# Routing slots summed to whole numbers, and half of a sequence's routing moved into the next body of the attention pipeline

### Which function is being tuned?

```python
logits = hn2 @ gate_w + gate_b                    # layer 0
idx = jnp.argmax(logits, axis=-1)
y = jnp.einsum('etf,efh->eth', mid, w2) + b2[:, None, :]
moe = y[idx, jnp.arange(hn2.shape[0])]
...
probs = jax.nn.softmax(logits, axis=-1)           # layer 1
top_v, top_i = jax.lax.top_k(probs, K)            # K = 2
routed = jnp.einsum('te,etd->td', gates, out_e).reshape(b, s, d)
```

### What does the change do?

The sum over the experts writes the whole number at once, so that the cast and its buffer are gone. The placing, the sum and (in layer 1) the gates of a sequence move from steps 6 and 7 of body `i-6` to step 1 of the body after it, behind that step's maximum. The scatter on GpSimd moves with them: it is now the first thing that GpSimd does in the next body, while the names are still written in the body before and wait for a scatter three sequences back instead of one. The rows of a new sequence wait for the scatter three sequences back instead of two. Each phase gets one more body at its end, in which only the last sequence's slots and scatter remain.

```diff
-        self.choice_parts, self.slot_parts = (7, 5) if layer else (3, 4)
+        self.choice_parts, self.slot_parts = (7, 4) if layer else (3, 3)
...
+        if begun(b - self.deep):
+            dve.wait_ge(*self.sent(b - self.deep))
         if begun(b - 2):
-            dve.wait_ge(*self.sent(b - 2))
             if self.layer:
                 dve.wait_ge(self.shared_out.sem, self.shared_out.after(b - 2))
...
             for k in range(self.k):
-                ins = nc.vector.reduce_sum(self.slot[:, :, k], self.placed[:, k, :, :], AX)
+                with nc.allow_low_precision(reason="one whole number and zeros are added"):
+                    ins = nc.vector.reduce_sum(self.idx[:, r, :, k], self.placed[:, k, :, :], AX)
             ch.step(ins)
...
         if part == self.slot_parts - 1:
-            ch.step(nc.vector.tensor_copy(self.idx[:, r, :, 0:self.k], self.slot[:, :, 0:self.k]))
             ch.end()
...
-        bodies = range(-1, items + 6)
+        bodies = range(-1, items + 7)
...
             for i in bodies:
+                if routed(i - 7):
+                    routed(i - 7).scatter(nc, pool, (i - 7) % SEQS, (i - 7) % DEEP)
                 if routed(i - 5):
                     routed(i - 5).rsqrt(nc, pool, (i - 5) % SEQS)
...
                 if routed(i - 6):
-                    routed(i - 6).name_rows(nc, pool, (i - 6) % SEQS, (i - 6) % DEEP, 1)
-                    routed(i - 6).scatter(nc, pool, (i - 6) % SEQS, (i - 6) % DEEP)
+                    routed(i - 6).name_rows(nc, pool, (i - 6) % SEQS, (i - 6) % DEEP, DEEP)
...
+                    if u == 1:
+                        take_slots(i - 7, 1, 2, 3)
                     if u == 2:
                         choices(i - 6, 0)
...
                         take_slots(i - 6, 0)
                         if alive(i - 4):
                             divide_out(i - 4)
-                        take_slots(i - 6, 1)
-                    if u == 7:
-                        take_slots(i - 6, 2, 3, 4)
```

More of the change, by code:

```diff
@@ L441, in __init__ @@
         self.others = ph.sb("others", [P, 2, E])
-        self.place, self.slot = ph.sb("place", [P, 2, E]), ph.sb("slot", [P, 2, 2])
+        self.place = ph.sb("place", [P, 2, E])
         self.placed, self.at_next = ph.sb("placed", [P, 2, 2, E]), ph.sb("at_next", [P, 2, E])
         self.over_sum, self.ex_next = ph.sb("over_sum", [P, 2]), ph.sb("ex_next", [P, 2])
-        self.choice_parts, self.slot_parts = (7, 5) if layer else (3, 4)
+        self.choice_parts, self.slot_parts = (7, 4) if layer else (3, 3)
         self.idx = ph.sb("s_idx", [P, deep, 2, 2], I32)
@@ L454, in __init__ @@
         self.counted = ph.count("counted", 1)
-        self.slots = ph.chain("slots", 7 if layer else 5)
+        self.slots = ph.chain("slots", 6 if layer else 4)
         self.named, self.doubled = ph.count("named", 1), ph.count("doubled", 1)
```

### What did one profiled run look like?

How to read it: one execution, slowest core, us unless ns; L and a number is a source line. 1 busy time by engine, 2 the same in 40 slices (tenths; PEclk the granted TensorE clock), 3 DMA queues, 4 the chain that set the end, 5 groups by cost and what they waited for, 6 DMA issues and landing times. The chain is left out here.

```text
span 2274.2 us, 52597 instructions
## 1 busy us (share of the span) xinstructions
PE 1814.3 (80%) x19000; PEld 1352.3 (59%) x19000; DVE 1355.1 (60%) x3970; ACT 1067.8 (47%) x1898; POOL 842.3 (37%) x1153
## 2 busy tenths in 40 slices
PE   0688775948999987887788969992898894999991
PEld 0344444934555544553687869991355543999991
DVE  2689983215666689986327844442588885234445
ACT  0377663413555676765235634440354442234440
POOL 2345522432222435542345733332244444233330
PEclk9699997967999999989798989995799997999996
DMA  6344321223444343430214311113444431111115
GB/s 225 99 108 101 92 67 35 64 69 93 108 106 105 88 113 92 109 92 25 57 52 120 94 47 51 49 45 82 99 116 120 116 85 44 47 49 49 51 47 155
DMA packets 218974, 191.28 MB, mean 84 GB/s; under 512 B 25804, under 2 KB 194892, under 8 KB 218531
## 3 DMA queue, kind: packets, MB, share of 16 engines
q1 hardware_dynamic: 191458, 152.12, 26.1%
q0 software_dynamic: 14208, 29.52, 3.9%
q10 hardware_dynamic: 13056, 6.29, 1.0%
HBM read 103.26 MB, written 88.88 MB: 84 GB/s over the span
## 5 line engine op out<-in xcount | busy, mean ns | idle before, releaser
L960 ACT ACTIVATE prob<-ps 128x1024 f32<-128x1024 f32 (+2 forms) x512 | 454.4, 888 | 314.4 <-PE ps L1265 311.7
L1096 DVE TENSOR_REDUCE m<-ps 128x4 f32<-128x1024 f32 (+1 forms) x384 | 416.9, 1086 | 148.2 <-PE ps L1247 141.2
L1662 POOL DMA_INDIRECT outs<-y,x_in x252 | 241.4, 958 | 478.1 <-DVE y L1609 477.5
L1693 PE MATMUL ps<-xT,ws 128*128 128x128 f32 x2896 | 365.4, 278 | 1.0 <-ACT ws L1638 1.0
L1693 PEld LDWEIGHTS ps<-xT,ws 128*128 128x128 f32 x2896 | 353.3, 195 | 3.7 <-issue 1.3
L1596 DVE TENSOR_TENSOR hidT<-sg,ps 128x512 f32<-128x512 f32 x174 | 119.7, 688 | 296.8 <-ACT sg L1618 296.8
L1709 PE MATMUL ps<-w,hidT 128*128 (+1 forms) x2016 | 266.7, 276 | 1.2 <-DVE hidT L1596 1.2
L1247 PE MATMUL ps<-k,q 48*128 48x256 bf16 (+2 forms) x2304 | 194.1, 258 | 89.9 <-DVE m L1096 67.4
L1283 PE MATMUL ps<-prob,v 128*32 128x256 f32 (+4 forms) x4608 | 254.5, 341 | 0.3
L1709 PEld LDWEIGHTS ps<-w,hidT 128*128 128x128 f32 x2016 | 245.3, 192 | 1.7 <-issue 1.6
L1618 ACT ACTIVATE sg<-ps 128x512 f32<-128x512 f32 x174 | 103.9, 597 | 273.5 <-PE ps L1693 273.5
(11 more groups left out here) (300 smaller groups left out, 3034.6 us busy)
## 6 DMA issues: line engine op xcount, KB each, us to landing
parts<-part SPq DMA_DIRECT2D x128, 192.0 KB
q<-parts SPq DMA_DIRECT2D x128, 192.0 KB, 3.4
k<-parts SPq DMA_DIRECT2D x128, 192.0 KB, 4.2
x_in<-rows SPq DMA_DIRECT2D x252, 66.0 KB, 1.9
parts<-part SPq DMA_DIRECT2D x128, 128.0 KB
parts<-part SPq DMA_DIRECT2D x128, 64.0 KB
w<-in_w SPq DMA_DIRECT2D x16, 384.0 KB
A<-outs ACTq DMA_DIRECT2D x48, 128.0 KB, 3.3
```

What stands on the lines that cost most here:

```text
L960: nc.scalar.activation(prob[:, unit % 4, :, 0:width], second_ps[:, :, 0:width], ACT.Exp, scale=SCALE).then_inc(exp_done.sem, 1)
L1096: ins = nc.vector.reduce_max(m[:, :, :, u], first_ps[:, :, 0:kind.first_width].rearrange("p h (t k) -> p t h k", t=2), AX)
L1662: nc.gpsimd.indirect_dma_start(out=c.outs[:, :], out_offset=bass.IndirectOffsetOnAxis(ap=x_in[:, i % TURN, D:D + 1].bitcast(I32), axis=0), ...
L1693: ins = nc.tensor.matmul(up[w][:, f * P:(f + 1) * P], weights[:, f * P:(f + 1) * P], xT[:, (i + 1) % 4, :], start=bool(layer), stop=bool(l ...
```

### How long did it take before?

| | |
|---|---|
| time, median of three runs | 2278.45 us (2275.58 to 2278.85) |
| profiled execution, its own time | 2276.1 us |
| span of the profile | 2274.2 us |
| busy: TensorE matmuls | 1814.3 us (80%) |
| busy: VectorE | 1355.1 us (60%) |
| busy: ScalarE | 1067.8 us (47%) |
| busy: GpSimd | 842.3 us (37%) |
| maxima of the first scores on VectorE (L1096) | 416.9 us in 384, 1086 ns each |

### Faster or slower?

Change in run time: -1.6%.

The changed kernel took 2239.65 us, median of four runs (2232.63 to 2243.32), against 2277.01 us for the kernel before; the ratio is 0.9838, with a 95% interval of 0.9815 to 0.9862. It is 37 us faster.

The account below looks back on a forecast made before the run. The prediction took a ring of TensorE score matmuls and VectorE maxima as the bound; 16 us in full bodies and 10 us in band bodies, less other waits, gave 23 us: 2255 us, 8 times in 10 between 2240 and 2271.

Parts of the forecast that it names:

- The reading of the long instructions: VectorE at a body's end: the 1.09 us cast and 0.59 us placing are held until GpSimd lets go of something shared.
- its price of 0.42 us a body: Full bodies: the transpose of the maxima waited 0.42 us for a cast queued behind, a wait the change would remove.
- The counter case: Cast of the maxima held under GpSimd's subtraction instead, scatters delaying square roots half a microsecond in thirty bodies: 2290 us; slower 0.05.
- The term of the full bodies: Two full phases: placing 0.42 us plus transpose's wait 0.42, about 0.8 us in some ten bodies each, 16 us.
- The term of the band: Band bodies: placing 0.88 us and its partner 0.16, so 1.0 us in nine or ten bodies, 10 us.
- the ring: Three attention phases: score matmul on TensorE, its maximum on VectorE, next matmul into the same bank; VectorE work between maxima delays TensorE.
- the room at the new place: At the new place VectorE sat idle 0.77 us before a maximum, room for three short instructions.
- The deduction: Over the whole kernel, some of the summed gains would be lost to other waits, leaving 23 us in all.

### Why was the prediction right in direction and too small?

**The main cause.** A body is one turn of the attention pipeline; "full" and "band" name the kind of attention. In the kernel before, VectorE's placing and its cast to whole numbers ran while GpSimd cut queries and keys with three subtractions of 1.15 us, and were held until the running subtraction ended: instructions of 0.17 us took 0.6 us (placing) and 1.09 us (cast) in the full phases and 1.05 us (placing) in the band phase. They stood between two maxima of scores for which TensorE waited. The band phase of the kernel before:

```profile
1691.45 1.05 DVE L631 TENSOR_TENSOR placed_6a<-place_6a,best_6a 128x16 f32<-128x16 f32 x1
...
1691.31 1.16 POOL L935 TENSOR_TENSOR part<-rest,part 128x512 bf16<-128x512 f32 x1
```

The change puts them into a stretch in which GpSimd does nothing; it took 37 us off (2277.01 to 2239.65, ratio 0.9838). With GpSimd's subtractions cut to 8 of 512 columns, so that nothing could be held for long, the old order ran in 2231 us, and the change was worth only 11 us. So some 26 of the 37 us hang on the subtractions. With short ones a band body in the old order lost 0.9 us, where the hold was 0.88 us, and a full body 1.1 us, where the holds were 0.42 and 0.92 us. What the other 11 us are was not taken apart beyond the 0.5 us of a band body below.

This is a lock and no slower rate: in the kernel before, all 51 placings and casts that took more than 0.3 us ended 0.01 to 0.05 us after a subtraction of GpSimd, whatever their size. The Trainium skill, page "SBUF — State Buffer", section "Who interferes with whom", says that VectorE and GpSimd share one pair of ports to SBUF, that casts and copies between places in SBUF can take both, and that then the one that comes later "fully blocks"; an instruction with two inputs in SBUF contends with a GpSimd instruction that reads SBUF. The traces agree: the cast was held (1.09 us against 0.17) and so was the placing, with its two inputs in SBUF (1.05 us against 0.165), while the maximum, which reads PSUM, took 1.21 us beside a subtraction and 1.23 us without one.

**The reading of the long instructions was right.** The prediction took the cast of 128x2 numbers for a held one, since it ended as the subtraction did. With only the sum written as a whole number and nothing moved, the kernel took 2269.73 us against 2275.06: the removed 1.09 us came back as 1.18 us on the next cast, that of the maxima. Pricing the cast at its own length, eighteen times 1.09 us, would have been wrong. That it was not priced so, but by the waits of TensorE behind it, was the good step; but even its price of 0.42 us a body did not come from the removal, which made a full body 0.06 us shorter (17.11 to 17.05). With the placing and the sum moved as well, a full body was about 0.9 us shorter; which part of that is the cast's was not tried.

**The counter case came about in part.** The prediction's way to a slower kernel was that the cast of the maxima would move up under a subtraction and be held there. It does: in four of eight steady full bodies of the first phase it took 0.39 to 0.46 us instead of 0.17. But it is held by the end of the second subtraction and not by the whole third one, since the maximum ahead of it, no longer behind a held placing, comes earlier. Once, in a body in which TensorE's granted clock had fallen (0.91 from 262 to 280 us), it met the third and took 1.17 us. The other half of that case, scatters that delay GpSimd's square roots, did not cost in the band body that was followed: the last scatter ended at 1701.02 and the square root's first instruction began at 1701.05, while the normalised rows that need it came at 1705.23.

**The term of the full bodies was about right for a body, and its total by luck.** Forecast were 0.8 us a body and 8 us a phase. In the ten bodies of the second full phase, 14.3 us were won (176.87 to 162.54 us), of which 5.3 us are three bodies that in the kernel before had 18.3 to 20.0 us at a granted clock of 0.75 to 0.90 and not the usual 17.1; the rest is 9 us. The first full phase was only 1.1 us shorter, since 7.9 us of its gain went in five bodies, four of them at a lower granted clock. Without these two effects each phase would have won about 9 us. That the two together gave 15.2 us where 16 were forecast is luck.

**The term of the band was mis-sized.** Forecast was 1.0 us a body, 0.88 for the placing's hold and 0.16 for a second placing, and 10 us in all; the body went from 19.45 to 18.04 us, and the phase lost 16.4 us. With short subtractions, the old order had 18.55 us and the new one 18.05. So 0.9 us are the hold, as forecast, and 0.5 us come from what leaves the ring though it is not held. The forecast had 0.16 us of that. It lacked the sums, the gates and the cast of layer 1, together 1.05 us (1693.24 to 1694.29 in one body) between the last maximum of one body and the first of the next. The kernel before shows the same without any edit: in its last three band bodies the placing came when no subtraction ran and took 0.17 us, and the change still made these bodies 0.5 us shorter (16.93 to 16.42 us the last). The prediction counted the room at the new place, but not the absence at the old one.

**The deduction was wrong for the sum.** "Some will be lost to other waits" took 3 us off. There is such a loss, TensorE's wait for the DMA of the maxima grew from 4.9 to 17.4 us, but the bodies' lengths already hold it. From the 23 us of the forecast to the 33 us between the two traces it is 6.4 us in the band, 3 us of this deduction and 1.3 us outside the three phases, less 0.8 us in the full phases; the other 4.5 us to 37 lie between the traced executions and the medians.

### What carries over to other kernels?

In this kernel the VectorE instructions that were many times as long as their size asks for, and ended as a GpSimd instruction ended, were held; the profile's page counts them as busy, and no list of waits names them. Removing such a one is worth little while the next instruction that needs the same thing steps into the same stretch: ask what will be held in its place, and move the whole group to where GpSimd waits (33 us with the cast kept, against 5 us for the cast's removal alone). Then look for what is still held: with GpSimd's subtractions cut short the changed kernel took 2220 us, 20 us less, though how much of that is holding is open. Before moving, price the group twice, by the hold that it escapes and by what leaves the path at the old place even when nothing is held.

### What did the runs show of the hardware that was not expected?

The hold is handed on whole: in the kernel with only the sum changed, the cast of the maxima waited 1.18 us from the start of GpSimd's third subtraction to its end, though it has 128x32 numbers and the cast that it replaced 128x2. And a held VectorE instruction gets its turn between two GpSimd instructions that follow each other at once: in the body shown of the kernel after, it ended 0.04 us ahead of the next subtraction's start, and that subtraction still took 1.17 us, as against 1.15 us elsewhere.

TensorE's granted clock moved single bodies more than the change did, and in both directions. The same body of the first full phase, before and after (us; busy us of PE, PEld, DVE, ACT and POOL; granted clock, DMA share, GB/s):

```profile
301.60:318.30 16.70, 13.25 (x158) 7.13 (x159) 13.71 (x33) 10.33 (x14) 3.14 (x5) 0.90 0.21 61
```

```profile
298.00:317.00 19.00, 15.66 (x157) 9.31 (x156) 13.55 (x31) 10.48 (x14) 3.14 (x5) 0.76 0.22 60
```

and one body of the second full phase, before and after:

```profile
979.00:999.00 20.00, 17.64 (x166) 10.64 (x166) 16.10 (x38) 12.32 (x18) 9.21 (x17) 0.75 0.33 87
```

```profile
968.40:984.40 16.00, 13.77 (x166) 8.24 (x166) 14.78 (x37) 12.34 (x19) 8.81 (x17) 1.00 0.40 110
```

A mean of 0.75 is a body that ran about half of its time at 1.2 GHz and half at 2.4 GHz. In the kernel after, TensorE went back to the lower level in the first phase (0.84 in the stretch from 122 to 123 us, 0.50 from 123 to 126) behind a wait of 1.44 us for the row of maxima: the four matmuls that project queries and keys, 1.12 us in another body, took 1.49 us there. It fell again (0.73 from 269 to 270 us) behind a second such wait, of 1.41 us.

```profile
121.73 0.39 PE L1266 MATMUL ps<-q,k 55*128 55x256 bf16 x4 [1.44 <-DMA q<-mT]
122.05 1.49 PE L1336 MATMUL ps<-nT,wqkv 128*128 128x256 f32 x4
...
268.98 0.39 PE L1266 MATMUL ps<-q,k 55*128 55x256 bf16 x4 [1.41 <-DMA q<-mT]
```

In these two traces the clock helped the changed kernel in the second phase (5.3 us), while the first has bodies of 17.4 to 19.2 us, 7.9 us more than the same bodies before (3.2 us in the two up to 132 us and 4.7 us in the three from 262 to 317 us), which is why that phase shows so little gain. The middle one of the three, at 0.97, has the cast held for 1.17 us and little loss of clock. Why the clock falls in one body and not in another was not tried, nor whether the waits for the DMA bring it about.
